# The first batch's score maxima taken in two parts of 16, with new places for the work of the first three steps

**Trace summary.** The page is one execution under the profiler, slowest core; times in us unless marked ns, Lnnn a source line. Parts: engine busy times, 40 slices in busy tenths (PEclk is TensorE's granted clock), DMA queues, the critical chain, the costliest instruction groups (busy, mean ns, idle before and its releaser), DMA issues.

```text
span 877.7 us, 13891 instructions
## 1 busy us (share of the span) xinstructions
PE 839.5 (96%) x4774; PEld 573.2 (65%) x4774; DVE 708.9 (81%) x1356; ACT 506.4 (58%) x921; POOL 648.7 (74%) x597
## 2 busy tenths in 40 slices
PE   6777998999999999999999999999999999999998
PEld 4444454666777767666777767666677767665667
DVE  4797467979898898979898898979798898875455
ACT  4546546665756565655756565655757556546521
POOL 2006666978887896978887887978887887879962
PEclk9769879999999999999999999999999999999999
DMA  7331312213131313222131413223121313101101
GB/s 228 85 79 31 87 46 64 69 51 83 31 105 47 111 47 85 72 57 80 42 95 42 112 47 91 67 59 86 51 83 38 110 46 86 47 19 31 46 16 37
DMA packets 51063, 59.39 MB, mean 68 GB/s; under 512 B 9553, under 2 KB 36497, under 8 KB 50929
## 3 DMA queue, kind: packets, MB, share of 16 engines
q1 hardware_dynamic: 49456, 57.62, 24.3%
q10 hardware_dynamic: 1536, 0.89, 0.5%
HBM read 21.25 MB, written 8.91 MB: 34 GB/s over the span
## 4 chain that ended last, share of the span: by engine, by line
PE 86%; DVE 7%; ACT 3%; POOL 2%; issue 1%; DMA 1%; SPq 0%; ACTq 0%; POOLq 0%
PE bST L1105 14%; PE bMX L1126 13%; PE bU L1089 13%; PE bL L1080 4%; PE bGA L1162 3%; DVE shift L855 3%; PE bU L1193 3%; PE bGF L1220 3%; PE bL L1206 3%; PE bGF L1193 3%; PE bGF L1217 3%; PE bL L1209 3%; PE bGF L1206 2%; PE bGF L1209 2%; PE bGA L1157 2%; PE bU L1217 2%
## 5 line engine op out<-in xcount | busy, mean ns | idle before, releaser
L653 ACT ACTIVATE E<-bST 128x512 f32<-128x512 f32 x512 | 289.0, 595 | 293.0 <-PE bST L1105 291.4
L855 DVE TENSOR_REDUCE shift<-bMX 128x1 fp32r<-128x512 f32 x496 | 329.8, 682 | 55.8 <-PE bMX L1126 52.2
L569 POOL TENSOR_TENSOR esum<-esum,E 128x512 f32<-128x512 f32 x256 | 321.9, 1288 | 14.3 <-ACT E L653 13.9
L569 POOL TENSOR_TENSOR esum<-E 128x512 f32<-128x512 f32 x128 | 161.7, 1293 | 91.6 <-ACT E L653 91.6
L1105 PE MATMUL bST<-CQS,KS 106*128 106x512 f32 x512 | 219.8, 435 | 3.1 <-ACT E L653 2.3
L1126 PE MATMUL bMX<-KS,CQX 98*128 98x512 f32 x496 | 215.1, 439 | 6.0 <-DVE shift L855 4.7
L1105 PEld LDWEIGHTS bST<-CQS,KS 106*128 106x128 f32 x512 | 97.5, 191 | 79.5 <-issue 42.0
L1126 PEld LDWEIGHTS bMX<-KS,CQX 98*128 98x128 f32 x496 | 96.1, 195 | 41.7 <-DVE shift L855 25.6
L1089 PE MATMUL bU<-E,V 128*32 128x512 f32 x1024 | 119.2, 606 | 0.0
L540 POOL TENSOR_TENSOR vareps<-mv,epsc 128x4 f32<-128x4 f32 x32 | 6.6, 207 | 98.6 <-DVE mv L845 98.6
L1089 PEld LDWEIGHTS bU<-E,V 128*32 128x32 f32 x1024 | 30.3, 111 | 70.6 <-issue 58.9
(11 more groups left out here) (236 smaller groups left out, 1518.2 us busy)
## 6 DMA issues: line engine op xcount, KB each, us to landing
KS<-gst SPq DMA_DIRECT2D x372, 64.0 KB, 2.3
x<-in_L_attn_h_t SPq DMA_DIRECT2D x17, 512.0 KB, 3.9
out<-w1nat SPq DMA_DIRECT2D x64, 128.0 KB, 1.8
xg<-in_L_attn_h_t SPq DMA_DIRECT2D x15, 512.0 KB, 4.1
CQS<-CQX SPq DMA_DIRECT2D x16, 192.0 KB, 2.5
E<-in_L_attn_W_O SPq DMA_DIRECT2D x1, 1024.0 KB
w1nat<-in_L_ffn_W SPq DMA_DIRECT2D x1, 1024.0 KB, 9.6
KS<-gst ACTq DMA_DIRECT2D x12, 64.0 KB, 2.1
```

The costliest lines, as they stand in the source:

```text
L569: g.tensor_tensor(esum[:, j, :], first, E[:, (q + kt) % NE, j, :], ALU.add).then_inc(es_done, 1)
L653: a.activation(E[:, q % NE, j, :], ST[n % 2][:, :], ACT.Exp, scale=SCALE).then_inc(e_done, 1)
L855: v.reduce_max(shift[b % 2][:, m % NT, KM + m // NT:KM + m // NT + 1], mx_bank(b, m)[0][:, :], AX.X).then_inc(mx_done, 1)
```

**Timings so far.**

| quantity | value |
|---|---|
| time, median of 3 runs | 879.11 us (878.48 to 879.38) |
| the profiled execution's own time | 879.54 us |
| its span | 877.7 us |
| PE busy | 839.5 us (96%) |
| DVE busy | 708.9 us (81%) |
| ACT busy | 506.4 us (58%) |
| POOL busy | 648.7 us (74%) |
| mean granted TensorE clock | 0.973 of full speed |
| share of the chain that ended last | PE 86%, DVE 7%, ACT 3%, POOL 2% |

**Task.**

```python
x = h_t                                     # (16, 512, 256) float32, 8 heads, d_k 128, d_c 32, d_r 32
# attention with a latent c of 32 columns
c_q, c_kv = ln(x) @ W_DQ + b_DQ, ln(x) @ W_DKV + b_DKV
q = concat(c_q @ W_UQ + b_UQ, c_q @ W_QR + b_QR)          # per head
k = concat(c_kv @ W_UK + b_UK, ln(x) @ W_KR + b_KR)
attn = softmax(q @ k.T / sqrt(160))                        # over 512 keys, with the row's maximum taken off
x = x + concat_heads(attn @ (c_kv @ W_UV + b_UV)) @ W_O + b_O
# feed-forward with weights quantized to -1, 0, 1
Wq = clip(round(W / (mean(abs(W)) + 1e-5)), -1, 1)         # W1 (1024, 256), W2 (256, 1024)
x = x + relu(ln(x) @ Wq1.T + b1) @ Wq2.T + b2
```

**Modification.** The maxima of batch 0 are taken in two parts. The 16 of heads 0 to 3 stay in step -1 (slots 0 to 7, two a slot), and task R of that step turns only them, into CQS[1] (the rows of the other four heads are zero there); the first 16 score tiles of batch 0 read CQS[1]. The 16 maxima of heads 4 to 7 go to slots 1 to 8 of step 0, beside the first score tiles, and a new task R1 at slot 10 turns all of them into CQS[0] for score tiles 16 to 31. The maxima of batch 1 start at slot 9 of step 0 rather than at slot 4, those of step 1 at slot 0 rather than 2. Steps -1, 0 and 1 have new tables of slots.

Beside that: the two extra key rows of heads 0 to 3 go from `grow` to KS by two direct DMAs, not by way of DRAM; the twelve first key DMAs are dealt anew to the two queues; normalized batch 1 is written over its own input in x2[0] rather than into the tile that also holds `grow`, so it no longer waits for the DMA out of that tile; its statistics are taken ahead of `key_weights`; the first X1 goes to another PSUM bank; the copies to RK and bkT move from ACT to DVE; and 12 + 1 matmuls of 32 columns that feed nothing (keep_busy) stand in for three of 128. The diff leaves out declarations of semaphores, the split of `clip_done` in two, and some waits that follow from the above.

```diff
@@ -40,14 +40,23 @@
 S_AT = {"ln a": 5, "ln b": 6, "ln2 a": 16, "ln2 b": 17}
 G_AT = {"battn": 0, "pow": 0, "H7": 8, "pow2": 12, "b2": 17, "H3": 31}
 
-FIRST_A = {-1: {0: "G1", 1: "V", 3: "X0", 5: "X1", 8: "K", 14: "G0", 26: "R"},
-           0: {1: "G1", 6: "V", 9: "X0", 11: "X1", 14: "K", 18: "G0", 29: "R"}}
-FIRST_V = {-1: {"G1": (0, 1), "K": (9, 1), "G0": (15, 0)},
-           0: {"G1": (1, 1), "ln stats a": (4, 0), "ln stats b": (4, 1), "K": (15, 1), "G0": (19, 0), "LT0": (21, 0), "rec0": (22, 0),
-               "back0": (22, 1), "un0": (24, 0)}}
-FIRST_S = {-1: {"ln a": 1, "ln b": 1}, 0: {"ln a": 7, "ln b": 8}}
-
-FIRST_MX = {-1: 0, 0: 4, 1: 2}
+FIRST_A = {-1: {0: "V", 3: "G1", 5: "X0", 6: "X1", 7: "K", 18: "G0", 29: "R"},
+           0: {4: "G1", 7: "V", 10: "R1", 12: "X0", 14: "X1", 16: "K", 19: "G0", 26: "R"},
+           1: {1: "G1", 3: "V", 8: "X0", 12: "X1", 14: "K", 17: "G0", 30: "R"}}
+FIRST_V = {-1: {"G1": (2, 1), "K": (7, 1), "G0": (10, 1)},
+           0: {"ln stats a": (2, 0), "ln stats b": (3, 0), "G1": (5, 1), "K": (18, 0), "G0": (19, 1),
+               "LT0": (21, 0), "rec0": (23, 1), "back0": (29, 1), "un0": (29, 1)},
+           1: {"low4": (0, 0), "ln stats a": (1, 0), "G1": (1, 0), "ln stats b": (2, 0), "H4": (2, 0),
+               "low5": (2, 1), "LT1": (3, 1), "rec1": (3, 1), "H5": (4, 1), "H6": (6, 0), "back1": (7, 1),
+               "un1": (8, 1), "O0": (11, 1), "O1": (11, 1), "ln2 stats": (13, 0), "K": (14, 1), "G0": (17, 0),
+               "low6": (19, 1), "LT0": (20, 1), "rec0": (20, 1), "back0": (20, 1), "Y0": (21, 0), "T0": (21, 1),
+               "Y1": (22, 0), "un0": (22, 1), "Y2": (23, 0), "T1": (23, 1), "H0": (24, 1), "H1": (26, 1),
+               "Y3": (26, 1), "low0": (29, 0), "H2": (29, 1), "low1": (31, 1), "low2": (31, 1)}}
+FIRST_S = {-1: {"ln a": 3, "ln b": 5},
+           0: {"ln a": 5, "ln b": 7},
+           1: {"ln a": 5, "ln b": 5}}
+
+FIRST_MX = {-1: 0, 0: 9, 1: 0}
 
...
@@ -64,7 +73,7 @@
         self.a, self.mx, self.sm, self.out, self.ffn = (live(s + d) for d in (2, 1, 0, -1, -2))
 
     def has_a(self, task):
-        return self.mx if task in ("G1", "V", "R") else self.a
+        return self.mx if task in ("G1", "V", "R", "R1") else self.a
 
...
@@ -308,19 +319,23 @@
 
         N_QK, N_QR, N_K, N_F, N_O = 4, 2, 6, 3, 6
         N_KS = 3 * G + 1
-        SCALE_AT, CLIP_AT, TURN_AT = 20, 28, 4
-        WARM = 3
+        SCALE_AT, CLIP_AT, TURN_AT, REST_AT = 25, 31, 6, 1
+        WARM = (12, 1, 0, 0)
 
         def a_index(st, task):
 
             mine = st.a_tasks().index(task)
-            return mine if st.s == -2 else st.s * len(TASKS_A) + len(TASKS_A) + 4 + mine
+            return mine if st.s == -2 else st.s * len(TASKS_A) + len(TASKS_A) + 4 + (st.s > 0) + mine
 
         def f_index(st, task):
 
...
@@ -328,15 +343,23 @@
 
             if st.s < -1:
                 return []
+            if st.s == -1:
+
+                lo, hi = [min(max(2 * (k - FIRST_MX[-1]), 0), SLOTS // NG) for k in (n, n + 1)]
+                return [(0, m) for m in range(lo, hi)]
+            found = []
             lo, hi = n + LEAD, n + LEAD + 1
             if st.s in FIRST_MX:
                 lo, hi = [min(m, max(2 * (m - LEAD - FIRST_MX[st.s]), 0)) for m in (lo, hi)]
-            return [(st.s + 1 + m // SLOTS, m % SLOTS) for m in range(lo, hi)
-                    if st.s + 1 + m // SLOTS < (NB if st.s > 0 else st.s + 2)]
+            if st.s == 0:
+                first, end = [min(max(2 * (k - REST_AT), 0), SLOTS // NG) for k in (n, n + 1)]
+                found = [(0, SLOTS // NG + m) for m in range(first, end)]
+            return found + [(st.s + 1 + m // SLOTS, m % SLOTS) for m in range(lo, hi)
+                            if st.s + 1 + m // SLOTS < (NB if st.s > 0 else st.s + 2)]
 
         def mx_bank(b, m):
 
-            banks = (MX[0], MX[1], U, GF) if b == 0 else MX
+            banks = MX if b else (MX[0], MX[1], U, GF) if m < SLOTS // NG else (MX[0], MX[1], U)
...
@@ -432,14 +455,16 @@
 
             def first_keys():
 
-                for j in range(2):
-                    for k in range(3):
-                        sp.dma_start(KS[0][k * DC:(k + 1) * DC, j, :].bitcast(F32),
-                                     gst[0][j * DC:(j + 1) * DC, k % 2, :].bitcast(F32)).then_inc(k_first[j], 16)
-                    if j == 0:
-                        sp.wait_ge(g_sent, 16)
-                        sp.wait_ge(mask_done[0], 1)
-                        sp.dma_start(KS[0][3 * DC:KM, 0:G, :].bitcast(F32), gscr[0, :, 0:G, :]).then_inc(k_first[0], 16)
+                for j, k in ((0, 1), (1, 0), (1, 1), (1, 2), (3, 0), (3, 1)):
+                    sp.dma_start(KS[0][k * DC:(k + 1) * DC, j, :].bitcast(F32),
+                                 gst[0][j * DC:(j + 1) * DC, k % 2, :].bitcast(F32)).then_inc(k_first[j], 16)
+
+            def first_rows():
+
+                sp.wait_ge(mask_done[0], 1)
+                for a in range(2):
+                    sp.dma_start(KS[0][3 * DC + a:3 * DC + a + 1, 0:G, :].bitcast(F32),
+                                 grow[DC:DC + G, a, :].bitcast(F32)).then_inc(k_first[0], 16)
 
...
@@ -464,14 +489,22 @@
                     p = 1 - st.par
 
                     sp.wait_ge(ga_free, a_index(st, "G1") + 1)
+                    if s == -1:
+                        sp.wait_ge(g_sent, 16)
                     key_rows(p, 1)
                     keys(p, 1)
+                    if s == 0:
+
+                        sp.wait_ge(st_full, SLOTS // NG)
                     sp.dma_start(CQS[p][0:3 * DC, :].bitcast(F32), CQX[p][0:3 * DC, :].bitcast(F32)).then_inc(cqs_in, 16)
                 if st.a:
                     made, read = a_index(st, "K") + 1, (s + 1) * N_KS * 16
                     sp.wait_ge(ga_free, made)
                     wait(sp, ks_in[1], read)
-                    sp.dma_start(gscr[st.par].rearrange("a h s -> h a s"), grow[DC:DC + H, :, :].bitcast(F32)).then_inc(g_sent, 16)
+                    if s == -2:
+                        first_rows()
+                    if s > -2:
+                        sp.dma_start(gscr[st.par].rearrange("a h s -> h a s"), grow[DC:DC + H, :, :].bitcast(F32)).then_inc(g_sent, 16)
 
                     if -2 < s < NB - 3:
...
@@ -483,6 +516,8 @@
                     sp.wait_ge(ga_free, a_index(st, "G0") + 1)
                     if s == -2:
                         first_keys()
+                        sp.dma_start(CQS[1][0:3 * DC, :].bitcast(F32), CQX[0][0:3 * DC, :].bitcast(F32)).then_inc(cq0_in, 16)
+                        sp.dma_start(gscr[0].rearrange("a h s -> h a s"), grow[DC:DC + H, :, :].bitcast(F32)).then_inc(g_sent, 16)
                     else:
                         keys(st.par, 0, s > -1)
                         sp.wait_ge(g_sent, (s + 3) * 16)
@@ -494,7 +529,8 @@
                         send(st, t)
                 if st.sm:
                     if s == 0:
-                        sp.wait_ge(xln_done, 2)
+
+                        sp.wait_ge(ga_free, a_index(before(st), "X1") + 1)
                     if s == 1:
                         sp.wait_ge(turn_done, 8)
                     if st.ffn:
...
@@ -637,8 +670,6 @@
 
             def step(st):
                 s = st.s
-                if s == -2:
-                    query_weights()
                 for n in range(SLOTS):
...
@@ -664,10 +695,10 @@
                                 last.then_inc(yln_done, 1)
                     for at, task in st.tasks_a.items():
                         if n == at + S_LATE.get(task, 0) and st.has_a(task):
+                            if s == -2 and task == "X0":
+                                latent_weights()
                             act_a_task(st, task, a_index(st, task))
                             if s == -2:
-                                if task == "X0":
-                                    latent_weights()
                                 if task == "G0":
                                     output_weights(0)
                                     first_keys(st, task, 0)
@@ -689,10 +720,8 @@
 
                 act.wait_ge(nm_done[0], s + 3)
                 src = x2[0] if s == -1 else xln
-                if s == -1:
-                    act.wait_ge(g_sent, 16)
                 for t in (2 * i, 2 * i + 1):
-                    last = a.activation(xln[:, t, :], src[:, t, :], ACT.Identity, bias=nmr[:, 0, t:t + 1],
+                    last = a.activation(src[:, t, :], src[:, t, :], ACT.Identity, bias=nmr[:, 0, t:t + 1],
                                         scale=rstd[:, 0, t:t + 1])
                 if i:
                     last.then_inc(xln_done, 1)
@@ -702,21 +731,23 @@
                 gr = int(task[1])
                 arrived = lambda j: k_first[j] if p == gr == 0 else ks_in[gr]
                 act.wait_ge(ga_free, a_index(st, task) + 1)
-                for j in range(2, G):
-                    for k in range(3):
```

(109 more changed lines are left out.)

**Estimate beforehand.** DVE was taken to bound the stretch before the first score tile, PE all the rest; 12 us gained there, 5 given back in step 0 and 1 gained in step 1 sum to -8: 871.0 us, range 863.5 to 877.5.

**After the run.** New time over old: 0.991, so faster.

The changed kernel takes 871.36 us (870.95 to 871.60) beside 879.25 us for the kernel before: a ratio of 0.991, 95% interval 0.9893 to 0.9927. The forecast total, 871.0 us, holds.

The account below looks back on a forecast made before the run.

Parts of the forecast that it names:

- the bound ahead of the first score tile: In the 27.9 us before the first score tile, DVE limits (busy 25.21 us, PE 20.99); PE limits all the rest.
- The first score tile, forecast 12 us earlier: End of step -1: the first score tile starts near 44 to 46 us instead of 57.34, minus 12 us.
- 16 reductions, 10 us: Before the first score tile: taking 16 of the 32 maxima off this stretch saves about 10 us.
- 1 to 2 us for an earlier start: Before the first score tile: direct row DMAs and lifted waits bring the maxima forward by 1 to 2 us.
- The give-back: Step 0: the 16 moved maxima add 7 us to PE and 10 to DVE, costing 5 us of the gain.
- the strongest way to the other side: Step 0: DVE falls behind, PE's clock stays 0.65, give-back 14 us, kernel about 881 us; chance of slower 0.08.
- The retuned slots: Step 1: its retuned slots gain 1 us.

**Why the time was right and three of its terms were not.**

The change has three parts. The split takes 16 of batch 0's 32 maxima behind the first score tiles. The slots are the new places of the other work in steps 0 and 1, with the turning of the quantized weights from slot 6 instead of 4. The opening is all that is new in step -1 and ahead of it. The maxima are the reductions on DVE, and each step makes 32 score tiles.

**The main cause.** The 8 us (871.36 beside 879.25 us; 868.25 beside 878.76 when measured again) hang on the new slots of steps 0 and 1. With the split and the new opening but the old slots the kernel took 879.32 us, ratio 1.0005 (0.9989 to 1.0021): nothing is left of the gain. Without the new slots neither of the other two parts, nor both together, brings the kernel below its old time: the opening alone took 879.95 us, and the split alone 884.28, 5.8 us slower than the kernel before (the opening on top of the split takes most of these away again). The slots alone gave 875.78 us, slots and opening 872.95, slots and split 874.19, all three 868.25.

Step 0 is where the slots work. With split and opening it takes 57.82 us with the old slots and 50.31 with the new, both at a granted clock of 0.84 and with the same 194 matmuls; PE's idle time in it is 7.3 and 1.7 us. The 16 moved maxima bring PE 7 us of work; only with the new slots do they fill its idle time. The waits of 2.0 and 0.8 us for ACT's copies of the turned weights are gone (3.3 us for w2T in the kernel before). From 50 to 160 us PE's waits for reductions are 2.2 us in one execution of the changed kernel and 3.0 in another, beside 4.0 before, although 16 more reductions stand there; with the split alone they rose to 7.2. Step 1 takes 52.36 us with the old slots and 52.12 with the new. Which of the moved tasks does how much was not tried.

**What bounds the stretch.** The prediction took DVE to be the bound ahead of the first score tile and PE that of all the rest. For the kernel before that is right: with 16 maxima fewer DVE's busy time in that stretch fell from 25.21 to 18.20 us and the stretch from 27.90 to 21.58. In the changed kernel DVE is the bound only until the last reduction, at 40.29 us; K and G0, on DVE, PE and ACT in turn, take it to 45.40 us, and the last 5 us are ACT's. In the steady part (160 to 400 us before, 151 to 200 us after, as read) both kernels keep PE busy without a gap at full clock. Step 0 lies between: there PE also waited for turned weights and reductions, 8.5 us of idle time before.

**The first score tile, forecast 12 us earlier at 44 to 46 us.** Wrong in size: it came at 50.17, 7.17 us earlier. The prediction took 16 reductions, 10 us, and 1 to 2 us for an earlier start off the old time, and let the turned maxima follow as before. The reductions were done at 40.29 us, 15.3 us earlier than before (55.57) and more than the sum had. The start of the maxima gave only 0.8 of that (28.59 beside 29.41 us); another 3 us come from DVE's part of batch 1's tasks K and G0, which stood among the 32 maxima and now stands behind the 16. The step that failed is the path from there. From the last reduction to the first score tile it was 1.8 us before and is 9.9 now: in the program of the engines K and G0 stand ahead of the turned maxima, until 45.40 us, and then ACT issues six key DMAs, 4.0 us, before its copy of 0.60 us.

With these DMAs moved behind the first exponentials the tile did start at 46.54 us. That was worth nothing certain: 869.60 us, with the first of the 16 moved reductions held behind the clip of the weights on DVE until 50.02 us. The clip, 5 us of DVE, is not in the prediction's sum; it is on the path of the moved maxima.

**The give-back, forecast 5 us.** The forecast was that step 0, with 16 maxima more, gives 5 us of the lead back. Too large. From the first exponential to the start of step 1 the kernel before took 48.16 us and the changed kernel 50.07, so 1.9 us came back; in a second execution of it 47.05, so none did. PE's busy time behind the first tile rose by 7.3 us, as forecast, DVE's by 6.9 and not by 10. With the old slots the same distance was 57.58 us: there the give-back was 9.4 us. So the strongest way to the other side, a give-back that makes the kernel slower, is real, and it is what happened to the split alone (884.28 us, beyond the 881 us given to it; its own terms come to 880). The prediction put it down to waits for DVE and the low clock. In the trace of the split alone the clock is not it: step 0 took 56.39 us on PE at a granted clock of 0.91, the kernel before 48.40 at 0.92. PE's busy time rose by 6.9 us for the moved maxima, and its idle time, 8.5 us before, was not filled but rose to 9.6.

**The retuned slots, forecast 1 us.** This term was mis-sized most, for the parts depend on each other and the sum took them one by one. In timed medians the slots are worth 3.0 us on the kernel before, 7.0 on the opening (879.95 to 872.95), 10.1 on the split (884.28 to 874.19) and 11.1 on both (879.32 to 868.25). That the total came out near is luck: -12 was too much and the rest too little. By the exponentials of the first profile it was -7.2 at the first tile, +1.9 in step 0, and -3.2 in step 1 (a lead of 5.3 us at the start of step 1 and 8.4 at the start of step 2, 162.50 beside 154.08 us).

**The clock.** In this pair of profiles those last 3.2 us come with the granted clock of TensorE and not with fewer waits. Step 1 of the kernel before, from its score tile 32 to tile 64 on PE, and of the changed kernel (again):

```profile
105.74:161.03 55.29, 50.96 (x215) 28.04 (x216) 39.91 (x77) 28.98 (x53) 39.18 (x36) 0.85 0.21 56
100.48:152.60 52.12, 46.14 (x215) 26.15 (x216) 40.16 (x77) 28.91 (x53) 37.48 (x35) 0.93 0.22 56
```

The same 215 matmuls keep PE busy for 4.8 us less at 0.93, while its idle time grows from 4.3 to 6.0 us. With split, opening and the old slots step 1 ran at 0.93 too and took 52.36 us. The kernel before ran one stretch of step 1 at half clock, all 24 matmuls in it:

```profile
120.00:130.00 10.00, 10.00 (x24) 6.47 (x24) 6.77 (x11) 3.07 (x7) 5.70 (x5) 0.50 0.01 2
```

There its first eight matmuls of the output projection took 3.62 us, and those of the changed kernel 1.99:

```profile
126.55 3.62 PE L1193 MATMUL bU<-M,un 128*128 128x256 f32 x8
```

```profile
118.32 1.99 PE L1259 MATMUL bU<-M,un 128*128 128x256 f32 x8
```

Over many executions this is about 2.7 us: of 48 of the kernel before, the 17 with a mean granted clock of 0.980 or more have a median of 876.48 us, the other 31 one of 879.20. All eight of the changed kernel have 0.978 or more. Whether the new program brings that about stays open. The clock isn't the cause as a whole: the fastest of the 48 took 875.76 us and the slowest of the eight 871.60, and the split alone took 882.83 us in an execution at 0.983. Nor do the matmuls that feed nothing matter to the time: with those as they were before the kernel took 868.23 us.

**What to carry to other kernels.**

When work is moved from a stretch where one engine is the bound into the next stage, the slots of that next stage can decide the gain, as they did here (879.32 us with the old ones, 868.25 with the new): price the receiving stage by its in-order waits (how many us PE waits there for that engine, and what else is queued on it, such as a one-time clip of 5 us), not by its busy share. For the near end, follow the moved result through everything that stands ahead of its consumer in program order, queued DMA issues included. And time a change of several parts in all combinations before giving the gain to the part that it is named for: here that part, the split, alone made the kernel 5.8 us slower.

**What was not expected of the hardware.**

The same program differed by 3.6 us between two profiled executions, most of it by the clock. In one profile of the changed kernel (871.30 us) the windows from 51 to 60 and 90 to 100 us read

```profile
51.00:60.00 9.00, 8.93 (x21) 6.09 (x20) 7.50 (x20) 4.88 (x9) 3.36 (x6) 0.52 0.03 7
90.00:100.00 10.00, 9.43 (x28) 6.40 (x27) 4.96 (x9) 4.54 (x9) 7.58 (x7) 0.66 0.39 102
```

and in another (867.75 us)

```profile
51.00:60.00 9.00, 7.80 (x27) 4.81 (x25) 8.40 (x21) 5.22 (x10) 4.07 (x7) 0.86 0.04 8
90.00:100.00 10.00, 8.82 (x38) 5.80 (x41) 5.68 (x12) 6.82 (x12) 9.91 (x9) 1.00 0.34 94
```

The first exponentials lie 0.3 us apart, the starts of step 1 3.3 us (101.07 and 97.75), with a granted clock of 0.84 and 0.96 in step 0; the two may have run on different chips. PE had come out of a gap of 3.8 us just ahead of the first window in both. The Trainium skill, "TensorE: Matmul & The Clock Gate", section "What's actually happening", says that the clock gate has two states, throttled by default and released by activity, and that the moment of release varies between runs of one kernel. The traces agree with both: matmuls of the same shape at 3.62 and 1.99 us for eight, and releases at different places in two executions of one program. So a gain below about 3 us can't be read from one profile of this kernel.

Six DMA issues in a row held ACT for 4.0 us, and PE waited 3.8 us for the copy behind them. The Trainium skill, "DMA: Bandwidth & Descriptors", section "Issuing engines are not separate DMA queues", says that issuing from several engines saves only the sequencer's time for it, which is usually small beside the transfer. Here an issue takes 0.5 to 0.9 us and a landing 2.0 us in the median: a single issue is the smaller of the two, but a burst of six is twice one landing. In this kernel that burst stood ahead of a copy that the first score tile waits for.
